# Loading projection weights as float32 on the SyncE queue, with casts on the engines, in an eight-core attention and expert kernel

## The chip, the cores and the metric

One Trainium2 chip, eight cores. Every core takes 2 of the 16 sequences and computes all of the layer for them; the cores exchange nothing. The time is the device time of the slowest core in microseconds. An "engine" is one of TensorE (PE, with PEld for its weight loads), VectorE (DVE), ScalarE (ACT), GpSimd (POOL) and SyncE (SP, which only issues DMAs here).

## The reference, cut to what matters

```python
# x: [16, 2048, 1024], 16 heads of 64
h = rmsnorm(x, g_attn)
q = l2norm(h @ Wq); k = l2norm(h @ Wk); v = h @ Wv
alpha = sigmoid(h @ Wg)
# per token: S = alpha*S + k (x) v ;  o = S q
x1 = x + o @ Wo
h = rmsnorm(x1, g_ffn)
y = layernorm(x + x1 + silu(h @ w1) * (h @ w2) @ w3)
# mixture layer: in each group of 16 tokens, each of 64 expert slots takes
# the token with the largest logit, applies f1, relu, f2, and gives it back
out = layernorm(y + mixture(y, controller, f1, f2, bias))
```

All inputs are float32. The kernel multiplies in bf16.

## The kernel before, in words

A core has 4096 tokens: 32 row tiles of 128 tokens, or 8 token tiles of 512. The program has three phases: attention (`tensor_A`, `vector_A`, ...), the feed-forward layer (`_B`) and the mixture layer (`_C`). There is no scheduler: each engine has its instructions in a list written by hand, and semaphores order them across engines.

Phase A runs over slots `s`, 0 to 36. In slot `s` the program projects for token tile `t = s // 4`: gate, query and key for two blocks of 128 columns (two heads each), and the values of one row tile. `fproj` multiplies a block of `WG`, `WQ` or `WK` (stationary, 8 matmuls of 128x512) into a PSUM bank; `vproj` multiplies 128 tokens with one half of `WV`. The slot's order on TensorE is: gate twice, query, key, a sum of squares for the query, query, key, values first half, the transposes of row tile `s + 4`, values second half. From slot 4 on the same slot also does the recurrence of row tile `s - 4`, and from slot 5 on the output projection with `WO` of row tile `s - 5`.

ScalarE turns the gate into an exponential and a logarithm (`expu`, `lnu`), evicts query, key and values (`qcopy`, `kcopy`, `vcopy`), and takes the exponentials of the norms (`expqk`). VectorE scans the gate (`scan`), adds it to the norms (`dqk`), scales the next row tile (`xnorm`), and evicts its transposes with the column `gacol` (`hevict`). GpSimd computes the inverse root (`rinv`) and multiplies query and key with their scales (lines 1404 and 1407), two of each per slot.

Rows and weights come in by GpSimd's queue, as DMAs that read float32 and write bf16 (`xpload`, `wload`): four row tiles, block 0 of the gate, query and key weights (256 columns), half of the value weights, two more row tiles; then GpSimd waits for the constants, computes four inverse roots, and issues the rest, up to `WO` and the controller. SyncE issues nine DMAs of constants, all on the semaphore `d_const`; TensorE, VectorE, ScalarE and GpSimd wait for all nine before their first work other than the squares. The last of them, `fbias`, has 4096 elements of 4 bytes each at its own place. The banks `P0` and `P1` go round: gate into P0 and P1, query P0, key P1, query P1, key P0, values P1 twice. So the next slot's gate waits for evictions only.

Of the kernel before, what the change touches and what calls it, by code (L numbers as in the profile page):

```python
# [27 lines left out]
NS = TOK // 128  # L28
# [19 lines left out]
def build_nc():  # L48
# [27 lines left out]
    def sb_in(stack):  # L76
# [36 lines left out]
    XN = [sbt("XN%d" % i, [128, D], BF16) for i in range(2)]  # L113
    QT = [QT0, sbt("QT1", [128, NHP, TW], BF16)]
# [8 lines left out]
    OT = [sbt("OT%d" % i, [128, NHP, 128], BF16) for i in range(2)]  # L123
    X2 = [PREG[:, i * D:(i + 1) * D] for i in range(2)]
# [72 lines left out]
        "d_const d_xp0 d_xp1 d_xw0 d_xw1 d_wg0 d_wg1 d_wg2 d_wg3 d_wqk0 d_wqk1 d_wqk2 d_wqk3 "  # L197
        "d_wv d_wv1 d_wo d_s20 d_s21 d_ss0 d_ss1 "
# [11 lines left out]
    NCONST = len(CN) + 3  # L210
# [7 lines left out]
    def xwcount(n):  # L218
        return 32 if n >= NS - 4 else 16 * (n // 2 + 2)

    def xbuf(n):
        if n < 8:
            return (XP[0][:, :], XP[1][:, :], XW[0], XW[1], X2[0], X2[1], XS[0], XS[1])[n]
        return XP[n % 2][:, :]

    def xsem(n):
        return ("d_xp0", "d_xp1", "d_xw0", "d_xw1", "d_xu0", "d_xu1", "d_xv0", "d_xv1")[n] if n < 8 else "d_xp%d" % (n % 2)

    def xcount(n):
        return 16 if n < 8 else 16 * (n // 2 - 2)  # L230
# [30 lines left out]
    def tensor_A(e):  # L261
        P0, P1, PSS, PTR, PS0, PS1, PO, PU = PK
        PTB = PKB[3]
        e.wait_ge(S["d_const"], 16 * NCONST)
# [13 lines left out]
        for s in range(NSLOT):  # L278
# [11 lines left out]
            def fproj(bank, wt, wsem, h, done):  # L290
                if s < 4:
                    e.wait_ge(S["d_%s%d" % (wsem, h // 2)], 16 if wsem == "wg" else 32)
# [5 lines left out]
            def vproj(bank, half):  # L298
                if s == 0:
                    e.wait_ge(S["d_wv1" if half else "d_wv"], 16)  # L300
# [84 lines left out]
            def ssq(h):  # L385
                e.wait_ge(S["s_sq"], h + 1)
                if h > 0:
                    e.wait_ge(S["s_lk"], h)
# [12 lines left out]
            if pj:  # L401
# [4 lines left out]
                fproj(P0, WG, "wg", 2 * j, "p_g")  # L406
                if s > 0:
                    e.wait_ge(S["s_v"], 2 * s)
                fproj(P1, WG, "wg", 2 * j + 1, "p_g")
# [8 lines left out]
            if pj:  # L418
                e.wait_ge(S["s_u"], 2 * s + 1)
                fproj(P0, WQ, "wqk", 2 * j, "p_q")  # L420
                e.wait_ge(S["s_u"], 2 * s + 2)
                fproj(P1, WK, "wqk", 2 * j, "p_k")
# [15 lines left out]
            if pj:  # L438
                ssq(2 * s)
                e.wait_ge(S["s_k"], 2 * s + 1)  # L440
                fproj(P1, WQ, "wqk", 2 * j + 1, "p_q")
# [5 lines left out]
                fproj(P0, WK, "wqk", 2 * j + 1, "p_k")  # L447
# [28 lines left out]
            if pj:  # L476
# [1231 lines left out]
```

## Time and profile before

| what | us |
|---|---|
| three runs | 2155.18, 2183.37, 2188.3; median 2183.37 |
| the profiled execution, its own time | 2166.86 |
| its span, core 7, the slowest of eight (2134.4 to 2165.3) | 2165.3 |
| TensorE busy in the span | 1982.1 (92%) |
| VectorE / ScalarE / GpSimd busy | 1131.6 / 836.1 / 551.2 |
| granted clock of TensorE, core 7, as a share of 2.4 GHz | 0.980 |

The profiled execution is one more run; its own time is the span and the little that lies around it. Busy shares are averages over three phases with different limits, so what a change in the first slots is worth is read from the first slots. In the rows further down, PE is TensorE, DVE VectorE, ACT ScalarE, POOL GpSimd, SPq the queue of SyncE; L294 is line 294 of the kernel. An arrow in brackets names what ended the idle time before a row.

### The profile page before, as it was taken

The page shows a single profiled execution, that of the slowest core. Times are in us where ns is not written, and L with a number is a line of the kernel's source. Part 1 is how long each engine was busy: PE and PEld are TensorE (multiplying, and loading weights), DVE is VectorE, ACT ScalarE, POOL GpSimd, SP SyncE. Part 2 cuts the span into 40 slices and gives each one's busy share as a digit, 9 for nine tenths or more (in the row PEclk, how much of TensorE's full clock was granted, in tenths as well). Part 3 has the DMA queues.
Part 4 walks back from the last instruction along what each step waited for, and adds up shares of the span by engine and source line. Part 5 has one row for each costly group of instructions (what it writes and reads, how often), then busy time and mean ns, then how long its engine had stood idle before and what let it go on. Part 6 is the DMA issues. An engine that isn't in the chain of part 4 may idle for free.

```text
span 2165.3 us, 43667 instructions; the slowest of 8 cores (2134.4 to 2165.3 us)
## 1 busy us (share of the span) xinstructions
PE 1982.1 (92%) x14624; PEld 963.3 (44%) x14624; DVE 1131.6 (52%) x2023; ACT 836.1 (39%) x1518; POOL 551.2 (25%) x743
## 2 busy tenths in 40 slices
PE   1899999999999949899999999999999998948897
PEld 0344444444444424444444444444444446832232
DVE  1567787777778755332333333332424226735666
ACT  1676666666666521202011120202020105735665
POOL 3233433433433441200001000000000013424554
PEclk9999999999999979999999999999999999978999
DMA  8911221221221269991706244010100044255654
GB/s 91 147 25 41 45 55 41 47 53 41 50 51 31 59 96 148 157 132 31 98 30 75 63 52 86 12 49 12 35 26 27 15 142 162 81 138 88 118 115 131
DMA packets 109174, 156.79 MB, mean 72 GB/s; under 512 B 19312, under 2 KB 60912, under 8 KB 107936
## 3 DMA queue, kind: packets, MB, share of 16 engines
q0 software_dynamic: 53424, 68.33, 23.4%
q1 hardware_dynamic: 55536, 85.68, 14.7%
q8 instruction: 126, 2.06, 0.4%
q14 instruction: 88, 0.72, 0.1%
HBM read 172.49 MB, written 59.24 MB: 107 GB/s over the span
## 4 chain that ended last, share of the span: by engine, by line
PE 72%; DMA 10%; issue 5%; DVE 5%; ACT 3%; POOL 2%; SPq 2%; DVEq 0%; ACTq 0%; POOLq 0%
PE PK L520 13%; PE PK L526 13%; PE PK L294 12%; PE PK L593 11%; PE PK L302 5%; PE PK L312 4%; PE PK L652 3%; DMA XSL<-xsd 3%; PE PK L707 2%; DMA W<-w 2%; DMA fbias<-fb 1%; PE PK L636 1%; DMA F<-pmd 1%; SPq L1633 1%; DVE BF L789 1%
## 5 line engine op out<-in xcount | busy, mean ns | idle before, releaser
L1263 ACT ACTIVATE SL<-PK 128x512 bf16<-128x512 f32 (+1 forms) x176 | 105.0, 597 | 781.0 <-PE PK L520 752.0
L946 DVE TENSOR_TENSOR UB<-SL,PK 128x512 bf16<-128x512 bf16 x168 | 115.5, 688 | 404.3 <-PE PK L526 403.5
L520 PE MATMUL PK<-H,W 128*128 128x512 bf16 x1344 | 319.4, 381 | 6.5 <-DMA xsd<-permreg 6.0
L526 PE MATMUL PK<-H,W 128*128 128x512 bf16 x1344 | 318.2, 380 | 0.0
L593 PE MATMUL PK<-W,UB 128*128 128x512 bf16 x1408 | 306.5, 379 | 5.9 <-DVE ZB L1006 3.9
L593 PEld LDWEIGHTS PK<-W,UB 128*128 128x128 bf16 x1408 | 137.2, 98 | 170.7 <-issue 6.9
L526 PEld LDWEIGHTS PK<-H,W 128*128 128x128 bf16 x1344 | 131.7, 98 | 159.5 <-issue 1.6
L520 PEld LDWEIGHTS PK<-H,W 128*128 128x128 bf16 x1344 | 128.1, 98 | 154.4 <-issue 11.7
L1404 POOL TENSOR_TENSOR QT<-QR,EQ 128x512 bf16<-128x512 bf16 x64 | 74.5, 1164 | 421.7 <-ACT EQ L1186 421.7
L294 PE MATMUL PK<-HT,WQ 128*128 128x512 bf16 x512 | 121.2, 379 | 2.3 <-ACT KR L1156 2.2
L302 PE MATMUL PK<-WV,HT 128*128 128x512 bf16 x512 | 123.2, 384 | 0.0
L312 PE MATMUL PK<-WO,OT 128*128 128x512 bf16 x512 | 123.0, 384 | 0.0
L294 PE MATMUL PK<-HT,WK 128*128 128x512 bf16 x512 | 120.9, 379 | 0.0
L294 PE MATMUL PK<-HT,WG 128*128 128x512 bf16 x512 | 118.3, 385 | 1.6 <-DVE HT L750 1.6
L1006 DVE TENSOR_TENSOR ZB<-PK,XSL 128x512 f32<-128x512 f32 x64 | 44.2, 690 | 142.1 <-PE PK L593 112.7
L1292 ACT CAST SE<-PK 128x512 bf16<-128x512 f32 x160 | 84.6, 593 | 68.0 <-PE PK L652 65.4
L1332 POOL TENSOR_SCALAR stats<-stats 128x1 f32<-128x1 f32 x32 | 7.2, 225 | 399.4 <-ACT HN L1254 399.4
L1425 POOL TENSOR_SCALAR RS<-BAG 128x1 f32<-128x1 f32 x32 | 7.1, 221 | 375.0 <-DVE BAG L1017 375.0
L1301 ACT CAST IB<-PK 128x512 bf16<-128x512 f32 x140 | 73.2, 588 | 63.8 <-PE PK L689 63.3
L836 DVE TENSOR_TENSOR SS<-TS,EE 128x256 bf16<-128x256 f32 x128 | 83.9, 656 | 13.3
L689 PE MATMUL PK<-F,permreg 128*32 128x512 bf16 x1024 | 73.6, 404 | 16.4 <-issue 7.7
L782 DVE TENSOR_SCALAR UF<-UF 128x512 f32<-128x512 f32 x64 | 37.8, 591 | 92.2 <-ACT UF L1132 92.2
(157 smaller groups left out, 3114.0 us busy)
## 6 DMA issues: line engine op xcount, KB each, us to landing
W<-w POOLq DMA_DIRECT2D x10, 1024.0 KB, 56.7
y<-OU SPq DMA_DIRECT2D x18, 512.0 KB, 9.9
x2d<-permreg SPq DMA_DIRECT2D x32, 256.0 KB, 2.0
xsd<-permreg SPq DMA_DIRECT2D x32, 256.0 KB, 2.0
X2L<-x2d SPq DMA_DIRECT2D x32, 256.0 KB, 3.4
XSL<-xsd SPq DMA_DIRECT2D x32, 256.0 KB, 3.1
f1d<-f POOLq DMA_DIRECT2D x4, 2048.0 KB, 24.7
f2d<-f POOLq DMA_DIRECT2D x4, 2048.0 KB, 44.3
```

Of the source, the lines that this page charges most:

```text
L294: i = e.matmul(bank[:, :], wt[:, kc, h * 128:(h + 1) * 128], ht[:, kc, :], start=(kc == 0), stop=(kc == NKC - 1))
L302: i = e.matmul(bank[:, :], ht[:, kc, j * 128:(j + 1) * 128], WV[:, kc, half * 512:(half + 1) * 512], start=(kc == 0), stop=(kc == NKC - 1))
L312: i = e.matmul(bank[:, :], OT[w % 2][:, kc, :], WO[:, kc, half * 512:(half + 1) * 512], start=(kc == 0), stop=(kc == NKC - 1))
L520: i = e.matmul(PK[b1][0:rows, :], W1[:, kc, mc * 128:mc * 128 + rows], H2[t % 2][:, kc, :], start=(kc == 0), stop=(kc == NKC - 1))
L526: i = e.matmul(PK[b2][0:rows, :], W2[:, kc, mc * 128:mc * 128 + rows], H2[t % 2][:, kc, :], start=(kc == 0), stop=(kc == NKC - 1))
L593: i = e.matmul(PZ[half][:, :], UB[:, kc, a * 128:(a + 1) * 128], W3[:, kc, half * 512:(half + 1) * 512], start=(kc == 0), stop=(kc == FC - 1))
L689: i = e.matmul(PK[2 * (k % 3) + half][q * 32:(q + 1) * 32, :], BD[p % 2][:, 4 * b + q, :], F2v[b // 2][:, (4 * b + q) % 8, half * 512:(hal ...
L836: e.tensor_tensor(SS[g][(cc + 1) % 3][:, :, :], TS[g][:, :, :], EE[mt % 2][:, 2 * mj + c + 1, 4 * g:4 * g + 4].rearrange("p a -> p a ()") ...
L946: e.tensor_tensor(UB[:, mc, :], SL[k % 2][:, :], PK[b2][:, :], ALU.mult).then_inc(S["v_u"], 1)
L1263: e.activation(SL[k % 2][0:rows, :], PK[w12bank(t, mc)[0]][0:rows, :], AF.Silu).then_inc(S["s_silu"], 1)
L1292: e.copy(SE[it % 2][:, 4 * hb:4 * hb + 4, :, a * 8:(a + 1) * 8], PK[(0, 2, 6)[n % 3] + hb][:, :].rearrange("p (k e g) -> p k e g", e=16, g ...
L1404: e.tensor_tensor(QT[t % 2][:, h % 8, :], QR[h % 2][:, :], EQ[:, :], ALU.mult).then_inc(S["g_q"], 1)
```

## The change

It does four things.

1. The projection weights are loaded by SyncE as float32 into five buffers `FS` of 128 x 8 x 256 (they lie where later slots keep other tiles), in 16 jobs of 256 columns: G0 Q0 K0 G1 Q1 K1 ... K3 V0 V1 V2 V3. An engine casts each into its bf16 tile: VectorE Q0 to Q3, V0 and V2, ScalarE G0, V1 and V3, GpSimd the other seven. A job from the sixth on waits until the buffer's last content has been cast. A projection waits for the cast, not for the DMA.
2. The first eight row tiles are loaded by SyncE as float32 into `XF`, between the weights; later ones come by GpSimd as before.
3. TensorE leaves out the value products in slots 0 to 3 and does those of the four row tiles at the end of slot 3, alternating banks P1 and P0; ScalarE evicts them there.
4. The constants are on three semaphores: `cols`, `ident` and `gacol` (which all engines wait for at the start), `bdm` and `maskc` (before the first sum of squares and the first mask), and the rest, issued last, before slot 32. `WO` and the controller are issued by GpSimd in slot 4, when all casts are done.

```diff
+    WJOBS = tuple((m, b) for b in range(4) for m in ("G", "Q", "K")) + tuple(("V", b) for b in range(4))
+    VCASTS = (("Q", 0), ("Q", 1), ("Q", 2), ("Q", 3), ("V", 0), ("V", 2))
+    SCASTS = (("G", 0), ("V", 1), ("V", 3))
+    GCASTS = (("K", 0), ("G", 1), ("K", 1), ("G", 2), ("K", 2), ("G", 3), ("K", 3))
...
 def fproj (TensorE)
-                    e.wait_ge(S["d_%s%d" % (wsem, h // 2)], 16 if wsem == "wg" else 32)
+                    e.wait_ge(*wcast(m, h // 2))
...
 TensorE, end of the slot
+            if s == 3:
+                for jj in range(4):
+                    if jj == 0:
+                        e.wait_ge(S["s_q"], 2 * s + 2)
+                    else:
+                        e.wait_ge(S["s_v"], 2 * jj - 1)
+                    vproj(P1, 0, jj)
+                    if jj == 0:
+                        e.wait_ge(S["s_k"], 2 * s + 2)
+                    else:
+                        e.wait_ge(S["s_v"], 2 * jj)
+                    vproj(P0, 1, jj)
...
 VectorE
+        def vcast(m, b):
+            src, dst, sem, n = wjob(m, b)
+            e.wait_ge(sem, n)
+            e.tensor_copy(dst, src).then_inc(S["v_cw"], 1)
...
+            if s < 3:
+                vcast("Q", s + 1)
             if s + 4 < NS:
                 hevict(s + 4)
+            if s == 3:
+                vcast("V", 0)
+                vcast("V", 2)
...
 ScalarE, end of the slot
             if pj:
-                vcopy(1)
                 expqk(2 * s + 1)
+            if s == 3:
+                scast("V", 1)
+                scast("V", 3)
+                for jj in range(4):
+                    vcopy(0, jj)
+                    vcopy(1, jj)
...
 GpSimd, after the key product
+                    if s < 3 and h == 2 * s:
+                        gcast("G", s + 1)
+                        gcast("K", s + 1)
...
 SyncE
+        def wfload(j):
+            m, b = WJOBS[j]
+            if j >= 5:
+                e.wait_ge(*wcast(*WJOBS[j - 5]))
+            e.dma_start(out=FS[j % 5][:, :, :], in_=dW["W" + m.lower()].rearrange("(k p) c -> p k c", p=128)
+                        [:, :, b * 256:(b + 1) * 256]).then_inc(S["d_fs%d" % (j % 5)], 16)
+        xfload(0)
         for k in ("cols", "ident"):
-            e.dma_start(out=CN[k][:, :], in_=dC[k]).then_inc(S["d_const"], 16)
+            e.dma_start(out=CN[k][:, :], in_=dC[k]).then_inc(S["d_c0"], 16)
+        xfload(1)
```

On TensorE, the end of slot 3 and the start of slot 4. `HT` is the normalised, transposed input, `WV` the value weights, `SK` the squares of the keys; L302 is `vproj`. Before:

```order
L294 MATMUL PK<-HT,WK 128x512 x8
L302 MATMUL PK<-WV,HT 128x512 x8
L389 MATMUL PK<-SQ,kbdm 128x512
L271 MATMUL PK<-kident,XN 128x128 x8
L394 MATMUL PK<-SK,kbdm 128x512
L302 MATMUL PK<-WV,HT 128x512 x8
L325 MATMUL PK<-kident,KT 128x128 x4
```

And in the changed kernel, where L328 is `vproj`:

```order
L319 MATMUL PK<-HT,WK 128x512 x8
L417 MATMUL PK<-SQ,kbdm 128x512
L296 MATMUL PK<-kident,XN 128x128 x8
L422 MATMUL PK<-SK,kbdm 128x512
L328 MATMUL PK<-WV,HT 128x512 x64
L351 MATMUL PK<-kident,KT 128x128 x4
```

The 64 value matmuls of four slots stand in one piece behind the last sum of squares; slots 0 to 2 have none.

On GpSimd, slot 0, before (`stats` is the inverse root of a row tile, `QT` and `KT` the scaled queries and keys):

```order
L1353 TENSOR_SCALAR stats<-stats 128x1
L1355 TENSOR_TENSOR stats<-stats,kcols 128x1
L1404 TENSOR_TENSOR QT<-QR,EQ 128x512
L1407 TENSOR_TENSOR KT<-KR,EK 128x512
L1404 TENSOR_TENSOR QT<-QR,EQ 128x512
L1407 TENSOR_TENSOR KT<-KR,EK 128x512
```

And in the changed kernel, where `FS` is a float32 buffer:

```order
L1429 TENSOR_SCALAR stats<-stats 128x1
L1431 TENSOR_TENSOR stats<-stats,kcols 128x1
L1473 TENSOR_TENSOR QT<-QR,EQ 128x512
L1476 TENSOR_TENSOR KT<-KR,EK 128x512
L1436 CAST WG<-FS 128x8x256
L1436 CAST WK<-FS 128x8x256
L1473 TENSOR_TENSOR QT<-QR,EQ 128x512
L1476 TENSOR_TENSOR KT<-KR,EK 128x512
```

Two casts now stand between the first key product and the second query product; slots 1 and 2 have the same. Ahead of slot 0 GpSimd had 14 weight DMAs of its own and that of `WO`, and now has one cast.

## Rows read from the trace of the kernel before

**Rows 1.** Windows by stage: busy us (x) per engine, clock, DMA share, GB/s

```profile
core 7: us, PE busy (x) PEld busy (x) DVE busy (x) ACT busy (x) POOL busy (x), PEclk, DMA share, GB/s
0.00:129.60 129.60, 71.94 (x340) 32.71 (x340) 48.05 (x89) 59.56 (x110) 42.83 (x59) 0.97 0.85 102
129.60:790.00 660.40, 634.03 (x5468) 309.51 (x5465) 511.71 (x1020) 414.70 (x783) 259.41 (x258) 0.99 0.23 47
```

**Rows 2.** Chain of waits, 0 to 135 us: start us, us, what

```profile
8.08 30.19 DMA fbias<-fb
...
50.56 9.69 PE PK L294 x32
```

**Rows 3.** Timeline, 0 to 60 us: start us, us, engine, line, op

```profile
8.98 1.06 ACT L1115 ACTIVATE XN<-XP 128x1024 bf16<-128x1024 bf16 x1
...
38.50 0.22 POOL L1353 TENSOR_SCALAR stats<-stats 128x1 f32<-128x1 f32 x1 [29.93 <-DMA fbias<-fb]
...
39.55 0.48 DVE L745 TENSOR_SCALAR XN<-XP,stats 128x1024 bf16<-128x1024 bf16 x1 [1.08 <-POOL stats L1355]
...
50.56 6.22 PE L294 MATMUL PK<-HT,WG 128*128 128x512 bf16 x16 [1.58 <-DVE HT L750]
```

**Rows 4.** Timeline of TensorE, slots 0 to 4

```profile
71.75 1.01 PE L271 MATMUL PK<-kident,XN 128*128 128x128 bf16 x8 [4.83 <-DVE XN L745]
...
72.98 3.55 PE L302 MATMUL PK<-WV,HT 128*128 128x512 bf16 x8
76.37 3.62 PE L294 MATMUL PK<-HT,WG 128*128 128x512 bf16 x16
...
94.06 3.62 PE L294 MATMUL PK<-HT,WG 128*128 128x512 bf16 x16
...
111.75 3.62 PE L294 MATMUL PK<-HT,WG 128*128 128x512 bf16 x16
...
129.66 3.62 PE L294 MATMUL PK<-HT,WG 128*128 128x512 bf16 x16
```

**Rows 5.** Windows of TensorE: its busy time, granted clock, DMA share, GB/s

```profile
72.00:77.00 5.00, 5.00 (x20) 0.57 1.31 163
90.00:100.00 10.00, 8.68 (x46) 1.00 1.11 151
```

**Rows 6.** DMA issues: count, KB each, median us to landing

```profile
F<-f1d SPq DMA_DIRECT2D x4, 2048.0 KB, 10.0
...
gacol<-ga SPq DMA_DIRECT2D x1, 4.0 KB, 7.4
```

**Rows 7.** Timeline of GpSimd, slots 0 and 2

```profile
71.19 1.32 POOL L1407 TENSOR_TENSOR KT<-KR,EK 128x512 bf16<-128x512 bf16 x1
...
109.43 1.15 POOL L1407 TENSOR_TENSOR KT<-KR,EK 128x512 bf16<-128x512 bf16 x1
```

**Rows 8.** Timeline of VectorE, end of slot 2

```profile
108.64 1.23 DVE L750 TENSOR_TENSOR HT<-PK,gacol 128x1024 bf16<-128x1024 bf16 x1 [1.25 <-PE PK L271]
109.83 1.29 DVE L812 SCALAR_TENSOR_TENSOR LQ<-LQ,BF 128x512 f32<-128x512 f32 x1
111.05 0.68 DVE L815 SCALAR_TENSOR_TENSOR LK<-LK,BF 128x512 f32<-128x512 f32 x1
```

**Rows 9.** Single lines: ns min/median/max; groups by form: busy us, mean ns

```profile
L1022 DVE TENSOR_SCALAR Y<-ZB,BAG,RS x32: 811/812/990, 942.6 to 1801.6; 128x1024 bf16<-128x1024 f32 x32
...
L782 DVE TENSOR_SCALAR UF<-UF x64: 426/461/1754, 54.9 to 755.0; 128x512 f32<-128x512 f32 x64
...
L1115 ACT ACTIVATE XN<-permreg x4: 1046/1047/1054, 67.8 to 113.5; 128x1024 bf16<-128x1024 bf16 x4
...
L1501 POOL COPY permreg<-IN 64x512 bf16<-64x512 bf16 x32 | 19.4, 607 | 8.1 <-DVE IN L1036 4.0 <-POOL permreg L1521 0.2 <-POOL RS L1514 0.2
...
L1521 POOL TENSOR_TENSOR F<-F,permtm 128x2048 bf16<-128x2048 bf16 x10 | 40.6, 4062 | 14.6 <-DMA F<-pmd 13.6 <-POOL permreg L1501 1.1
```

**Rows 10.** Timeline of SyncE's queue, mixture phase

```profile
2007.34 4.54 SPq L1633 DMA_DIRECT2D permreg<-pmd  x8
```

More of the change, by code:

```diff
@@ L113, in build_nc @@
     XN = [sbt("XN%d" % i, [128, D], BF16) for i in range(2)]
+    sf = contextlib.ExitStack()
+    sbt = sb_in(sf)
+    FS = [sbt("FS%d" % i, [128, NKC, 256], F32) for i in range(5)]
+    XF3 = sbt("XF3", [128, D], F32)
+    sf.close()
+    sbt = sb_in(sa)
     QT = [QT0, sbt("QT1", [128, NHP, TW], BF16)]
@@ L296, in fproj, with vproj @@
                 i.then_inc(S[done], 1)
-            def vproj(bank, half):
-                if s == 0:
-                    e.wait_ge(S["d_wv1" if half else "d_wv"], 16)
+            def vproj(bank, half, j=j):
+                if s == 3 and j == 0:
+                    e.wait_ge(*wcast("V", 2 * half))
+                    e.wait_ge(*wcast("V", 2 * half + 1))
                 for kc in range(NKC):
@@ L870, in vector_A @@
             if gl:
+                if s == LAG_G:
+                    e.wait_ge(S["d_c1"], 16 * 2)
                 amask(0)
@@ L1116, in xsq, with scast @@
                          accum_out=ST[:, n:n + 1]).then_inc(S["s_ss"], 1)
+        def scast(m, b):
+            src, dst, sem, n = wjob(m, b)
+            e.wait_ge(sem, n)
+            e.copy(dst, src).then_inc(S["s_cw"], 1)
         for n in range(4):
             xsq(n)
-        e.wait_ge(S["d_const"], 16 * NCONST)
+        e.wait_ge(S["d_c0"], 16 * 3)
+        scast("G", 0)
         for s in range(NSLOT):
@@ L1190, in expqk, with vcopy @@
                 e.activation(EK[:, :], LK[:, :], AF.Exp, scale=-0.5).then_inc(S["s_ek"], 1)
-            def vcopy(half):
-                e.wait_ge(S["p_v"], 2 * s + half + 1)
-                e.copy(VT[t % 2][:, j, half * 512:(half + 1) * 512], P1[:, :]).then_inc(S["s_v"], 1)
+            def vcopy(half, j=j):
+                e.wait_ge(S["p_v"], 8 * t + 2 * j + half + 1)
+                if s == 4 and half == 0:
+                    allcast(e)
+                e.copy(VT[t % 2][:, j, half * 512:(half + 1) * 512], (P1, P0 if s == 3 else P1)[half][:, :]
+                       ).then_inc(S["s_v"], 1)
             def ocopy(g):
@@ L1241, in scalar_A @@
                 ocopy(1)
+            if s >= 4 and pj:
+                vcopy(1)
             if pj:
-                vcopy(1)
                 expqk(2 * s + 1)
+            if s == 3:
[4 more added lines that the diff above has]
+                    vcopy(1, jj)
             if s + 5 < NS:
@@ L1395, in gpsimd_A @@
                 rinv(4)
+            if s == 4:
+                allcast(e)
             if LAG_G <= s < NS:
                 xwload(s - LAG_G)
+            if s == 4:
+                wload(WO, "Wo", "d_wo", 0, 1024)
+                e.dma_start(out=CTL[:, :, :], in_=dW["ctl"].rearrange("(c p) e s -> p c (e s)", p=128)
+                            ).then_inc(S["d_wo"], 16)
             if s == NS - 3:
```

124 lines of the change are left out of this document (76 added, 48 removed).

## The prediction

> **What bounds the kernel now.** I read the busy time by stage first [rows 1]. Up to 129.6 us (slots 0 to 3, token tile 0) TensorE works 71.9 of 129.6 us; from there to 790 us it works 634 of 660. So the program is bound by TensorE from slot 4 on, and only the head of 129.6 us has room. What the change does to the time is what it does to the moment at which slot 4 starts, since everything behind it keeps its order. That moment is the start of slot 4's gate projection, 129.66 us [rows 4].
>
> The chain of waits shows the head in two pieces [rows 2]: 30.2 us in which nothing runs until the last constant, `fbias`, has landed at 38.3 us, and then work. The timeline shows what hangs on it [rows 3]: GpSimd's first square root at 38.50, VectorE's first normalised row at 39.55, TensorE's first gate projection at 50.56, so 12.3 us from the landing to the first projection. ScalarE had its first squares at 8.98 already. Then slot 0 lasts 25.8 us (50.56 to 76.37), slots 1 and 2 17.7 us each (to 94.06 and 111.75), slot 3 17.9 [rows 4]. Slot 0 is long for a 4.83 us wait on the row of tile 1, and since the 8 value matmuls behind it took 3.55 us at a granted clock of 0.57, the 1.2 GHz level for most of that stretch, against 1.00 later [rows 5]: 1.9 us more than such 8 take elsewhere (3.62 us for 16 of the same size, less what overlaps).
>
> **The change, part by part.** The terms are made against the profiled execution, 2166.9 us (span 2165.3 and 1.6 around it).
>
> *Start, -29.1.* The engines now wait for three constants. SyncE issues row tile 0, two small ones, tile 1, then `gacol`, at some 0.4 us each. In before `gacol` took 7.4 us to land [rows 6]. Now two float32 tiles (1.05 MB) are ahead of it. The cast loads write 151 GB/s of bf16 [rows 5], so they read 302 GB/s, and 1.05 MB takes 3.5 us: data from 3 to 6.5 us, `gacol` behind it. I take 8.5 us; the ends are 6.5 (its own cost nothing) and 11. The same 12.3 us follow, and 0.7 for float32 rows: VectorE needs 0.81 us for 1024 float32 into bf16 [rows 9] against 0.48 [rows 3], and two of the four lie on the path. First projection 8.5 + 12.3 + 0.7 = 21.5, not 50.56. ScalarE's cast of the first gate block is over before it: 1 MB takes 3.5 us by the same rate, so behind the four rows G0, Q0 and K0 land at about 15, 19 and 22. If a landing were 6 us later, it would show here.
>
> *Slot 0, -1.7.* Without its value products TensorE is done with slot 0 sooner, but the wait for the row of tile 1 stays: the path runs over ScalarE, GpSimd and VectorE. New is GpSimd's order: the cast of the next gate block stands behind the first key product. That product ended at 72.5 [rows 7]; ScalarE's square ahead of it moves up by an eviction, 0.5. A float32 cast on GpSimd is not in the trace. Nearest: a copy of 64x512 bf16 in 0.61 us, so 2.4 for 2048 by four; the far end is the two-input product of 128x2048, 4.06 us [rows 9]; the low end 1.9, a little under the copy. I take 2.4. Slot 1 can start at 72.0 + 2.4 + 0.25 = 74.65, 24.1 us after slot 0.
>
> *Slots 1 and 2, +2.6.* Slot 2 began at 94.06 and its first key product ended at 110.58 [rows 7], 16.5 us in; that path (gate, ScalarE, scan, query, key) is not touched. The cast of G and the hand-over make it 16.4 + 2.65 = 19.0 against 17.7 before. So the 3.5 us of value products leave each slot and nothing is won: the wait for the gate block takes their place. Between the last key projection and this start TensorE has only two small products and a transpose, some 6 us nearly idle.
>
> *Clock, +5.7.* A gap of 4.8 us brought the low clock in before [rows 4, 5]. The gaps at the starts of slots 1, 2 and 3 are longer. I charge 1.9 us for each. Ends: 0 and 2.6 each (16 gate matmuls took 6.22 us at the very start against 3.62 [rows 3, 4]).
>
> *Slot 3, +21.5.* The value products of four slots, 64 matmuls at 0.216 us, are 13.8 us in one piece, and wait for casts of V0 and V1. VectorE's eviction of the last row of tile 1 ends 15.8 us into a slot [rows 8], 0.5 sooner now. Then two casts on VectorE: 0.81 us for 1024 and 0.43 for 512 elements give 1.6 for 2048 [rows 9], so 3.2, ends 2.4 and 4.4; then two products of 0.68, an exponential of 0.6, and on ScalarE two casts of 2.1 each (twice 1.05 for 1024 [rows 9]); the first opens the value products: 15.3 + 3.2 + 1.4 + 0.6 + 2.1 + hand-overs = 23. With 13.8, the clock's 1.9 and the last eviction slot 4 starts 39.4 us in, against 17.9.
>
> *Loads behind, 0.* The last V block is asked for when G3 has been cast, near 88 us, and two blocks then take 9 us; they are wanted near 105. `WO`, once issued at 56 us, is now issued in slot 4: 2.1 MB at 151 GB/s is 14 us, and its first use is in slot 5, about 30 us later (slots there last 23.6 us [rows 1]). If that cover were gone, 5 to 10 us would be lost once. The last four constants are used from slot 32 on.
>
> Sum: -29.1 - 1.7 + 2.6 + 5.7 + 21.5 = -1.0 us.
>
> A rule that speaks against the change: slot 2's query term took 1.29 us on VectorE beside GpSimd's key product, 0.68 for the term next to it [rows 8]. The Trainium skill, SBUF — State Buffer, "Who interferes with whom", says that a VectorE instruction with two SBUF inputs contends with GpSimd's reads, and that in a two-port mode the one that comes second is fully blocked for the other's whole instruction. The row agrees. By that rule each GpSimd cast can hold up VectorE's two terms of the second head.
>
> What this could cost is worked out from rows: two casts of 2.4 from 110.6 on would hold the last term until 115.4, where it ended at 111.7 [rows 8]; most lies under TensorE's wait, about 1.3 us per slot do not, 4 in three. It is in the upper end and in rival C.
>
> **Base.** The profile took 2166.9; the runs shown are 2155.2, 2183.4 and 2188.3, whose median is 16.5 above it. No row says which is nearer the next runs, so I put the sum on the median of all four, 2175.1: forecast 2174.
>
> **Rivals.**
>
> B. The clock stays up, and constants are early: -7.6 for the four clock terms, -1.5 for GpSimd casts of 1.9, -2 at the start. Sum -12: 2163. For it: TensorE isn't wholly idle in the gaps. Against: 4.8 us were enough in slot 0.
>
> C. Slower by GpSimd: its casts take 4.06 us as the product of 2048 elements does, in slots 0, 1, 2: +4.9; with the port's 4 more the sum is +8: 2183. It is the cast's length that decides: beyond 2.8 us each the change is slower than before. For it: GpSimd's products take 1.15 us for 512 [rows 7]. Against: a copy has one input.
>
> D. Slower by data: SyncE's queue doesn't reach the rate. Eight row pieces, 0.52 MB, took 4.5 us to issue [rows 10], 9 us per MB; 18 MB of weights and rows then end near 173, slot 4 starts near 190, +60: 2235. It decides from 5.2 us per MB, when K1 is late for slot 0's cast (21.5 + 24 us, 6.5 MB behind the first rows). Against: `f1d` blocks of 2.1 MB land in 10.0 us on that queue [rows 6].
>
> The Trainium skill, DMA: Bandwidth & Descriptors, "Specifications", gives about 358 GB/s of HBM per core, and line rate for pieces from 512 bytes; these have 1024. An estimate by it is 2.9 us per MB and rules D out. The sum by it would be the same, as loads don't bind.
>
> E. The change doesn't do what it says: if `gacol` behind two tiles landed past 20 us, the gain at the start would be 17, the sum +11: 2186. Only traffic on one queue speaks for it.
>
> **How the numbers follow.** Forecast 0.46, B 0.27, C 0.18, D 0.03, E 0.03, the rest 0.03 for mixtures. All but D are differences of at most 12 us, 0.6%, far within the 2% that a measurement of this kernel can tell from no change. Faster by over 2% (44 us) would need slot 4 to start at 86 us: the first projection at 21.5 and TensorE's bare work of four slots, some 60 us, end near 82, so 0.03 with all accidents of the runs. Slower by over 2%: D and a little, 0.04. Same: 0.93. The range: the unknown terms span -12 to +11; on the lowest run shown this gives 2143, on the highest 2199; I draw it in by a little at each end, 2145 to 2197.
>
> **What would show it.** Right: the first gate projection at 19 to 25 us; starts of slots 1, 2 and 3 released by a GpSimd cast of 2 to 3 us; a granted clock well under 1 at each; no wait of any cast for its load after slot 0; slot 4 at 122 to 135 us, and stages behind it as long as before. The steps that carry most: slot 3 at 39 us instead of 18, and the start 29 us sooner. Wrong: slot periods under 17 us (GpSimd not on the path), casts that wait for DMA, a projection that waits for `WO`, or a slot 4 before 115 us.

## The result, and the profile after

| what | us |
|---|---|
| changed kernel, median of 22 runs | 2181.54 (2161.83 to 2366.49) |
| kernel before, 22 runs beside them | 2161.18 (2152.55 to 2470.21) |
| ratio of the two | 1.0078, interval 1.0053 to 1.0103 |
| the profiled execution of the changed kernel, slowest span | 2182.74, 2181.1 |

The change made the kernel 0.8% slower where I had forecast no difference: inside the 2% that I called the limit of a measurement, but outside the interval of these runs. Ratios leave out runs in which a whole die ran at a clock far below the others, and counts of pairs of cores, further down, leave out pairs whose mean clock was under 0.93.

The first slots went as forecast. TensorE on core 2, one line for each slot's gate (L319), then the value products (L328), in the timeline of the changed kernel:

```profile
22.90 5.16 PE L319 MATMUL PK<-HT,WG 128*128 128x512 bf16 x16 [1.58 <-DVE HT L800]
...
46.55 5.28 PE L319 MATMUL PK<-HT,WG 128*128 128x512 bf16 x16 [2.29 <-POOL WG L1436]
...
67.42 5.09 PE L319 MATMUL PK<-HT,WG 128*128 128x512 bf16 x16 [3.63 <-POOL WG L1436]
...
87.98 5.05 PE L319 MATMUL PK<-HT,WG 128*128 128x512 bf16 x16 [3.55 <-POOL WG L1436]
...
111.86 15.42 PE L328 MATMUL PK<-WV,HT 128*128 128x512 bf16 x64 [6.87 <-ACT WV L1180]
...
128.10 3.61 PE L319 MATMUL PK<-HT,WG 128*128 128x512 bf16 x16 [0.60 <-ACT VT L1261]
```

This answers to [rows 4]. The first projection begins at 22.90 (50.56 before), and the gates of slots 1, 2 and 3 are released by GpSimd's cast after 2.3 to 3.6 us of idle time. Each takes 5.1 to 5.3 us, not 3.62, since the clock has fallen. Slot 3 takes 40.1 us, and slot 4 begins at 128.10, against 129.66 before. Those are two single cores; the mean is 128.8 us for the eight cores of before and 128.8 for cores 0 to 5 of the changed kernel, so the head as a whole is as long as it was.

The constant and the casts, on the same core: the DMA issue, then the single lines (ns min/median/max). L1436 is GpSimd's cast, L789 VectorE's, L1180 ScalarE's, L866 the key's norm term on VectorE.

```profile
gacol<-ga SPq DMA_DIRECT2D x1, 4.0 KB, 6.4
```

```profile
L1436 POOL CAST WK<-FS x4: 1889/2347/2347, 25.2 to 87.8; 128x2048 bf16<-128x2048 f32 x4
```

```profile
L789 DVE CAST WQ<-FS x4: 1218/1218/2169, 22.6 to 82.2; 128x2048 bf16<-128x2048 f32 x4
```

```profile
L1180 ACT CAST WV<-FS x2: 1882/1887/1892, 109.8 to 111.6; 128x2048 bf16<-128x2048 f32 x2
```

```profile
L866 DVE SCALAR_TENSOR_TENSOR LK<-LK,BF x8: 680/693/2372, 36.4 to 108.5; 128x512 f32<-128x512 f32 x8
```

The cost is elsewhere, and not on every core. The view by core:

```profile
core 2: 2149.0 us, clock 0.973
...
core 6: 2181.1 us, clock 0.961
core 7: 2170.7 us, clock 0.960
```

Cores 6 and 7 are 33 and 22 us behind the mean of the others (2138.9 to 2160.7, mean 2148.3). The windows say where; first core 6, then core 2 (TensorE's granted clock is the third number from the right, ahead of DMA share and GB/s):

```profile
100.00:120.00 20.00, 11.04 (x38) 4.17 (x38) 8.20 (x9) 10.50 (x15) 6.19 (x5) 0.60 0.19 14
120.00:140.00 20.00, 19.26 (x96) 8.29 (x97) 2.94 (x6) 7.62 (x13) 3.21 (x5) 0.81 0.17 23
...
200.00:250.00 50.00, 49.06 (x371) 23.19 (x377) 35.07 (x64) 27.59 (x51) 17.59 (x18) 0.81 0.20 43
250.00:300.00 50.00, 48.95 (x401) 24.05 (x408) 39.23 (x78) 31.43 (x60) 18.09 (x18) 0.97 0.21 44
```

```profile
100.00:120.00 20.00, 10.94 (x48) 4.45 (x47) 7.24 (x8) 11.11 (x16) 5.12 (x5) 0.74 0.24 16
120.00:140.00 20.00, 18.48 (x131) 8.69 (x129) 7.91 (x19) 10.04 (x18) 3.26 (x5) 1.00 0.44 57
...
200.00:250.00 50.00, 48.77 (x407) 23.58 (x406) 40.25 (x79) 31.85 (x60) 21.14 (x20) 1.00 0.24 49
```

TensorE is equally busy in both, but on core 6 it is granted 0.81 of full speed from 97 us, in slot 3, until about 259 us (with 14 us at 0.50 in between, around its wait for the value weights), and finishes fewer matmuls in each window: 371 against 407 in 50 us. That is a third level beside full and half; the rows of before show none of it.

I call such a piece, some 160 us at 0.81 on both cores of a pair (0 and 1, 2 and 3, 4 and 5, 6 and 7), a long stretch. In the 22 runs of the changed kernel pairs of cores whose mean clock is at 0.970 or above (56) have a mean span of 2149.2 us, those one stretch lower (26, near 0.961) 2170.8, those two lower (4, near 0.947) 2200.4. The slowest core decides the time, so one pair in four is enough. 18 of the 22 runs had one: runs whose worst pair had one stretch took 2169.1 to 2189.7 us (14 runs), with two 2203.3 to 2210.2 (4), and the three without any 2161.8 to 2171.4. Of the 22 runs of before beside them 10 lie between 2152.5 and 2157.4, where there is no room for one.

### The profile page after: what moved, and what is told of

Read it like the earlier page. It is cut to its first block, busy times and chain, and to the rows that moved or that the text cites. A ratio compares the mean times of both kernels' runs of the same rounds, so it can differ in the third digit from the quotient of the medians.

```text
span 2181.1 us, 43487 instructions; the slowest of 8 cores (2138.9 to 2181.1 us)
## 1 busy us (share of the span) xinstructions
PE 1995.1 (91%) x14383; PEld 972.2 (45%) x14624; DVE 1151.9 (53%) x2029; ACT 843.8 (39%) x1521; POOL 552.3 (25%) x728
## 4 chain that ended last, share of the span: by engine, by line
PE 70%; DMA 9%; DVE 7%; issue 7%; ACT 3%; POOL 2%; SPq 2%; DVEq 0%; ACTq 0%; POOLq 0%; another core or an unknown queue 0%
PE PK L565 13%; PE PK L571 12%; PE PK L319 11%; PE PK L638 10%; PE PK L328 5%; PE PK L338 4%; PE PK L697 3%; DMA XSL<-xsd 3%; DMA F<-pmd 2%; DMA W<-w 2%; PE PK L752 2%; DVE BF L840 1%; SPq L1736 1%; PE PK L681 1%; DVE AM L872 1%
## 5 line engine op out<-in xcount | busy, mean ns | idle before, releaser
L319 PE MATMUL PK<-HT,WG 128*128 128x512 bf16 x489 | 125.0, 406 | 14.5 <-POOL WG L1436 10.8
L328 PE MATMUL PK<-WV,HT 128*128 128x512 bf16 x499 | 126.1, 400 | 9.0 <-ACT WV L1180 6.7
L319 PE MATMUL PK<-HT,WQ 128*128 128x512 bf16 x500 | 123.0, 389 | 3.4 <-ACT KR L1221 1.9
L319 PE MATMUL PK<-HT,WK 128*128 128x512 bf16 x488 | 122.3, 389 | 0.9
L833 DVE TENSOR_SCALAR UF<-UF 128x512 f32<-128x512 f32 x64 | 42.9, 670 | 98.3 <-ACT UF L1197 98.3
L319 PEld LDWEIGHTS PK<-HT,WG 128*128 128x128 bf16 x512 | 51.3, 103 | 74.5 <-issue 34.4
## 6 DMA issues: line engine op xcount, KB each, us to landing
f1d<-f POOLq DMA_DIRECT2D x4, 2048.0 KB, 21.6
```

What stands on the lines that cost most here:

```text
L319: i = e.matmul(bank[:, :], wt[:, kc, h * 128:(h + 1) * 128], ht[:, kc, :], start=(kc == 0), stop=(kc == NKC - 1))
L328: i = e.matmul(bank[:, :], ht[:, kc, j * 128:(j + 1) * 128], WV[:, kc, half * 512:(half + 1) * 512], start=(kc == 0), stop=(kc == NKC - 1))
```

## The experiments

There were five sets of runs: e1 to e4, e5 to e8, f1 to f4, g1 to g4, h1 and h2. They ran on four chips (g on that of e5 to e8), each set beside runs of the kernel before. Besides the ratio I use two readings that separate the two effects. *Clean* is the mean span of the pairs without a long stretch, by their mean clock; it shows what a kernel does itself. Clean pairs of one kernel spread by 3 to 6 us around their mean (standard deviation), so a mean of 20 or more is good to about 1 us and one of 6 to 10 to about 2. The *share* is how many of the pairs have one or two stretches. Four pairs whose clock lies between the groups are in neither. Pairs of one run are not independent of each other, so small differences between shares prove little.

### First set: what draws the stretch

Theory T: the interruptions of TensorE at the starts of slots 1 to 3 do. R: what costs time is the work of the first slots itself. L: the float32 loads draw the stretch.

**e1_consts.** The kernel before with the constants in three groups alone.

```diff
-        e.wait_ge(S["d_const"], 16 * NCONST)
+        e.wait_ge(S["d_c0"], 16 * 3)
...
+        e.wait_ge(S["d_wo"], 32)
+        for k in ("bdP", "tie"):
+            e.dma_start(out=CN[k][:, :], in_=dC[k]).then_inc(S["d_c2"], 16)
...
```

> Part 4 of the change alone, on the kernel before: constants in three groups (the third after the weights are in), all loads still by GpSimd's casting DMAs. Three theories are tested by these runs. Theory T: the first slots cost as much as they gain, and what makes the changed kernel slower is a stretch at a granted clock of 0.81 on one pair of cores, which follows from TensorE's interruptions at the starts of slots 1 to 3. Rival R: the slowdown is the work of the first slots itself (slot 3 above all). Rival L: the low clock follows from the float32 loads at 300 GB/s on all cores. All three expect the first gate projection near 22 us instead of 50, slots 1 and 2 at 17.7 us, slot 4 near 102 us and a ratio of 0.987 to 0.990 to the kernel before. T and L expect no stretch at 0.81 beyond what the kernel before shows. If the weights came late instead, slots would wait for DMAs and the gain would be under 10 us.

Ratio 0.9919 (0.9887 to 0.9951). Clean 2114.5 (8 pairs) against 2142.7 of before (23): -28.2; the forecast for the start was -29.1. It would be more but for the long stretches, share 14 of 22 (before 31 of 54). Core 0 in the windows:

```profile
20.00:40.00 20.00, 15.89 (x65) 6.53 (x63) 8.38 (x17) 10.75 (x20) 9.42 (x12) 1.00 1.15 151
40.00:60.00 20.00, 13.42 (x49) 5.41 (x50) 8.79 (x18) 8.33 (x17) 6.48 (x8) 0.78 1.26 156
60.00:80.00 20.00, 18.52 (x74) 7.88 (x76) 8.53 (x15) 13.56 (x26) 5.46 (x6) 0.81 1.22 146
```

The 1.00 of the first window misses the low clock of the first gate, which took 5.65 us and not 3.62; the record of the clock begins with its first rise, near 26 us. There are no waits for casts here, yet the stretch begins at 52 to 53 us, on six cores. It comes 4 to 6 us behind a rise of the clock that before has too, the one that ends the wait of slot 0 for the row of tile 1. So neither the interruptions of T nor the loads of L are needed for a stretch. But before has them as often (31 of 54), so this run does not say whether either adds any.

**e2_vend.** The kernel before with the value products of tile 0 at the end of slot 3 alone.

```diff
+            if s == 3:
+                for jj in range(4):
...
+                    vproj(P1, 0, jj)
...
+                    vproj(P0, 1, jj)
```

> Part 3 of the change alone, on the kernel before: value products of tile 0 in one piece at the end of slot 3, loads and constants as before. By the rows of slot 2, ScalarE and VectorE need some 15.8 us per slot without the evictions of values, so slots 1 to 3 take 15.8 each, 64 matmuls of 13.8 us follow, and slot 4 starts near 134 us instead of 129.7: 4 us later. T: TensorE's gaps of 2 to 3 us per slot are shorter than in the changed kernel; if they let the clock fall, a pair of cores at 0.81 appears in some runs and the ratio is 1.004 to 1.010, else 1.001 to 1.003. R: 1.002. L: never 0.81 from this part, 1.002.

Ratio 1.0111 (0.9997 to 1.0225), an interval that reaches 1; clean +8.5 (15 pairs), share 9 of 24, no more than before's. On core 7 slot 4 starts at 139.16, so the piece costs twice what I expected. There the value piece is 15.6 us, while slots 1 and 2, which have given theirs up, take 17.0 and 17.4 (17.7 before). The clock falls to half at the start of each slot here too, though no cast is waited for: 5.2 us for 16 gate matmuls.

**e3_early.** The changed kernel with GpSimd's casts ahead of the first query product (in slot 0 the cast of K stays behind the first key product).

```diff
+            if s < 3:
+                gcast("G", s + 1)
+            if 0 < s < 3:
+                gcast("K", s + 1)
...
-                    if s < 3 and h == 2 * s:
-                        gcast("G", s + 1)
-                        gcast("K", s + 1)
+                    if h == 0:
+                        gcast("K", 1)
```

> The changed kernel with GpSimd's casts of the next gate block (and the key block in slots 1 and 2) ahead of the slot's first query product, where GpSimd is idle for some 9 us, not behind the key product. T: the waits of 2.3 to 4.8 us for the gate block go, slots 1 and 2 take 16 to 17.5 us instead of 21, slot 4 starts 10 us sooner (near 118), the clock falls less often at slot starts, and the stretch at 0.81 becomes rarer: ratio 0.990 to 0.997. R: -10 us against the changed kernel, ratio near 1.003. L: the stretch at 0.81 stays as often as in the changed kernel.

Ratio 1.002 (0.9955 to 1.0084), clean 2141.8 (20 pairs), 0.9 below before; share 22 of 42, as before's within the scatter. On core 1:

```profile
43.92 4.83 PE L319 MATMUL PK<-HT,WG 128*128 128x512 bf16 x16
...
63.95 5.05 PE L319 MATMUL PK<-HT,WG 128*128 128x512 bf16 x16
...
82.90 3.61 PE L319 MATMUL PK<-HT,WG 128*128 128x512 bf16 x16
...
107.07 16.00 PE L328 MATMUL PK<-WV,HT 128*128 128x512 bf16 x64 [7.01 <-ACT WV L1180]
```

The gates wait for no cast any more, and slot 4 starts at 123.90. So GpSimd's place in the order did cost time, half of what was expected: slots 1 and 2 are 19 to 20 us long and not 16 to 17.5.

**e4_vslots.** The changed kernel with the value weights loaded by two casting DMAs of GpSimd at the start, and the value products back in their slots.

```diff
+        wload(WV, "Wv", "d_xv0", 0, 512)
+        wload(WV, "Wv", "d_xv1", 512, 1024)
...
```

> The changed kernel with part 3 undone: the value weights come by two casting DMAs of GpSimd at the start, value products are back in their slots, gate, query and key weights still come as float32 and are cast. T: TensorE has value products between its last key projection and the next gate, so it waits only 1 to 2 us for the gate block, the clock stays up, no pair at 0.81; slots 1 to 3 take 19 us each, slot 4 starts near 105 us, ratio 0.986 to 0.992. R: the same time from the head. L: the loads are as dense as in the changed kernel, so the stretch at 0.81 stays and the ratio is near 0.996.

Ratio 1.0146 (1.0103 to 1.019), a miss. Clean 2133.9 (8 pairs), 8.8 below before, so the kernel itself is better; but 22 of 30 pairs have a stretch, nine of them two. The first gate is at 33.28 on core 2, and slot 4 starts at 121 to 123 us and not near 105. The 4 MB of value weights are now loaded beside the rows and the first blocks; that they are what delays these was not tested by itself.

### Second set: the changed kernel beside its neighbours

**e5_after.** The changed kernel, unedited.

> The changed kernel as it is, beside the next three. Theory K (the change itself brings the stretches of about 160 us at a granted clock of 0.81, by the rises from 0.5 to 1.0 that it adds at the starts of slots 1 to 3): among pairs of cores the share with at least one such stretch (mean clock of the pair under about 0.968) is at least 0.15 above that of the kernel before in the same runs, and the ratio is 1.006 to 1.012. Rival S (the stretches come with the chip and the hour, whatever the kernel): the shares agree within 0.1, and the ratio is that of the pairs without one, 6 us of 2150, 1.002 to 1.004.

Ratio 0.9997 (0.9972 to 1.0022), below the forecasts of both theories: on this chip the loss is gone. The stretches are hardly there (2 of 46 pairs); the four profiles of this set show short pieces at 0.81 of 4 to 12 us instead, on cores 4 to 7 alone. On cores 0 to 3, clean 2149.5 (22 pairs) against 2145.3 (44): +4.2.

**e7_fill.** The changed kernel with fillers on TensorE, into an unused bank.

```diff
+            if s in (1, 2, 3):
+                fill(20)
...
+            if s < 3:
+                fill(8)
```

`fill(n)` is n matmuls of 256 columns; the 20 stand ahead of the gate, the 8 ahead of the transposes.

> The changed kernel with idle-time filler on TensorE in slots 1 to 3: 20 matmuls of 256 columns ahead of the gate projection and 8 ahead of the transposes, into a bank that nobody reads; they only take idle time. Both theories: the 0.5 stretches at the starts of slots 1 to 3 go, each slot is 1.5 to 2 us shorter, slot 4 starts 5 to 6 us sooner (123 to 125 instead of 128 to 131), pairs without a 0.81 stretch end 5 us sooner than those of the changed kernel. Theory K: the share of pairs with a 0.81 stretch falls to that of the kernel before, ratio 0.997 to 1.000. Rival D (dense work beside the casts and loads draws it, and more so without pauses): the share rises and it sets in 25 to 40 us after the first matmuls, ratio 1.003 to 1.010.

Ratio 0.9985 (0.9959 to 1.0011), clean 2145.8 (22 pairs), 3.7 below the changed kernel's; with the two pairs of lowest clock, which are left out of it, 2146.8 and 2.7. Core 0:

```profile
67.94 3.61 PE L319 MATMUL PK<-HT,WG 128*128 128x512 bf16 x16 [1.48 <-POOL WG L1443]
...
87.03 3.61 PE L319 MATMUL PK<-HT,WG 128*128 128x512 bf16 x16 [1.48 <-POOL WG L1443]
...
125.96 3.61 PE L319 MATMUL PK<-HT,WG 128*128 128x512 bf16 x16 [0.60 <-ACT VT L1268]
```

With fillers the gates of slots 1 to 3 run at the full clock: 3.61 us each (3.62 in slot 1, at 48.42) against 5.1 to 5.3. That shows the clock term and its size, 1.5 us each. Ahead of slots 2 and 3 the clock no longer falls. In slot 0 it still does, from 41 to 48 us on this core, but it is back up when the gate of slot 1 begins.

**e8_warm.** e1_consts with fillers on the identity between the first transposes.

```diff
+        for _ in range(24):
+            e.matmul(PU[:, 0:128], CN["ident"][:, :], CN["ident"][:, :], start=True, stop=True)
         for n in range(4):
             xtr(n)
+            for _ in range(14):
+                e.matmul(PU[:, 0:128], CN["ident"][:, :], CN["ident"][:, :], start=True, stop=True)
```

> The kernel before with the constants in three groups alone (2149.86 in an earlier session, where three of four pairs of cores showed the 0.81 stretch from 25 us after the first matmuls) with filler on TensorE between the first transposes, so that the clock has risen before the first gate projection. If the stretch is drawn by the rise under projections, it goes: pairs at 2108 to 2125, ratio 0.980 to 0.985. If it is drawn by the start of work on all cores, it stays on half of the pairs or more and sets in some 25 us after the first matmul: ratio 0.990 to 0.994.

Ratio 0.9862 (0.9829 to 0.9895), the fastest version; clean 2121.7 (12 pairs), 23.6 below before. The first gate runs at the full clock, 3.61 us for 16 on core 1 where it took 6.22 in [rows 3]. On a chip without long stretches the run does not tell its theories apart.

**e6_consts_vend.** Before with the constants in groups and the value products at the end: the changed kernel without float32 loads and casts.

> The kernel before with the constants in three groups and the value products of tile 0 at the end of slot 3, weights and rows still by GpSimd's casting DMAs: the changed kernel without its float32 loads and casts. First gate projection 22, slots 0 to 2 at 17 to 20 us each, slot 4 at 107 to 112, 20 us sooner than in the changed kernel, pairs without a 0.81 stretch at 2120 to 2135. Theory K: fewer stretches than the changed kernel has, ratio 0.985 to 0.990. Rival S: as many as its neighbours in the session, ratio 0.988 to 0.997.

Ratio 0.9909 (0.9873 to 0.9945), clean 2127.9 (12 pairs): -17.4. Slot 4 starts at 111 to 116 us. So the value piece costs 9 to 11 beside the constants, and the float32 loads and casts the other 21.6 up to the changed kernel.

### Third set, on a chip with long stretches

**f1_after**, the changed kernel again:

> The changed kernel again, unedited, on whatever chip it is given. Pairs of cores without any stretch at a granted clock of 0.81: mean of their two spans 2.5 to 6 us above that of the kernel before (4.2 beside e7_fill, on cores 0 to 3). Theory S (the chip decides whether, and how long, a stretch at 0.81 lasts): on a chip with stretches of 160 us, the kernel before has them in the same share of pairs as this one, within 0.1, ratio 1.001 to 1.004; on a chip with none or short ones, the same ratio. Theory K (the change draws them, where a chip has the long ones): share 0.15 or more above that of before, ratio 1.005 to 1.012, on such a chip alone.

**f2_fill**, with the fillers of e7_fill:

> The changed kernel with the fillers in slots 1 to 3 again. Pairs without a 0.81 stretch 3.7 us below the changed kernel's (mean of the two spans), as measured in e7_fill. On a chip with long stretches: by theory K as many of them as the kernel before has, ratio 0.998 to 1.001; if what draws them is the density of work in the first slots instead, more than the changed kernel, ratio over 1.005.

**f3_warm**, as e8_warm:

> Constants in three groups alone, with fillers between the first transposes. On a chip without long stretches 0.985 to 0.988, as in e8_warm. On a chip with long ones: 0.992 (as the same kernel without fillers had there) if all that counts is that the projections begin with all cores at once at 22 us; 0.982 to 0.987 if a clock that rose under lighter work spares the stretch.

**f4_early_fill**, the casts of e3_early and the fillers together:

> The changed kernel with GpSimd's casts of G and K moved ahead of the slot's first query product and the fillers: if the two gains add, 7.5 (early casts) and 3.7 (fillers), pairs without a 0.81 stretch end 11 us below the changed kernel's, 6 to 8 below before, ratio 0.996 to 0.998. If both fill the same gap, they end 7 to 8 below the changed kernel's, ratio 0.998 to 1.000.

| kernel | ratio, interval | clean (pairs) | share with a long stretch |
|---|---|---|---|
| before | 1 | 2143.0 (44) | 38 of 82 |
| f1_after | 1.0093, 1.0019 to 1.0167 | 2143.7 (10) | 21 of 31 |
| f2_fill | 1.0146, 1.0091 to 1.0202 | 2146.4 (6) | 18 of 24 |
| f3_warm | 0.9846, 0.9797 to 0.9895 | 2117.0 (27) | 17 of 45 |
| f4_early_fill | 1.0006, 0.9954 to 1.0058 | 2143.0 (19) | 33 of 52 |

Here the changed kernel itself is level with before and is yet slower, by its stretches: the first result again. The fillers took away the falls of the clock ahead of slots 2 and 3, and the share did not fall. Core 2 of f2_fill: first the pause that stayed, the wait for the row of tile 1 in slot 0, then windows:

```profile
42.16 1.01 PE L296 MATMUL PK<-kident,XN 128*128 128x128 bf16 x8 [5.16 <-DVE XN L802]
...
40.00:46.40 6.40, 4.24 (x24) 3.06 (x25) 5.99 (x5) 0.60 (x1) 6.40 (x5) 0.50 0.27 82
47.00:51.50 4.50, 4.15 (x22) 1.83 (x20) 2.01 (x2) 2.78 (x6) 4.35 (x5) 1.00 1.01 353
52.00:60.00 8.00, 7.19 (x28) 2.84 (x27) 5.33 (x14) 5.03 (x11) 0.11 (x1) 0.81 0.76 238
...
60.00:80.00 20.00, 16.91 (x84) 8.26 (x82) 11.99 (x21) 11.90 (x23) 10.10 (x8) 0.81 0.52 166
80.00:100.00 20.00, 16.92 (x84) 8.26 (x82) 10.46 (x18) 12.15 (x22) 10.74 (x9) 0.81 0.52 136
...
220.00:240.00 20.00, 20.00 (x186) 9.97 (x184) 15.99 (x33) 13.25 (x26) 6.89 (x8) 1.00 0.18 34
```

All six cores with a stretch there got it 4 to 5 us behind that rise, which before has too. So K (the change brings the stretches by the rises of the clock that it adds) missed its forecast for this run, and the rises at slots 2 and 3 are not needed for a stretch. They can still be one way in: in the two profiles of the changed kernel unedited in which cores had a stretch of 160 us in the head, the first result's and f1_after's, all six such cores got it 3 to 6 us behind a rise at 69 to 93 us, at the start of slot 2 or 3, which the kernel before does not have. K is open in this form.

f3_warm lies in the range that I gave for a clock risen under lighter work sparing the stretch, but its share, 17 of 45 beside 38 of 82, is not far enough down to show it. Early casts and fillers do not add: f4_early_fill is level with before in the clean pairs, as e3_early was. A second stretch comes in the feed-forward phase, as on core 7 of f1_after (from 919 us):

```profile
880.00:900.00 20.00, 20.00 (x135) 9.24 (x132) 7.09 (x13) 2.97 (x5) 2.12 (x1) 1.00 1.24 138
900.00:1000.00 100.00, 93.74 (x385) 40.48 (x384) 29.14 (x43) 10.82 (x19) 12.06 (x20) 0.81 0.85 136
```

Cores 0 to 3 of the same profile had something longer as well: 395 us at this level, from 27 us on for cores 2 and 3 and from 1727 us for cores 0 and 1, and 5 us after its end the next piece. On cores 0 and 1 it set in 765 us or more behind the last rise. What makes a piece 160 or 395 us long is open.

### Fourth and fifth set: which part, and where in the kernel before

**g1_before**, **g2_after**, **g3_consts_vend** (e6 again) and **g4_vend** (e2 again), on the second set's chip:

> The kernel before, unedited, profiled and timed as the next three are. Ratio 1 within 0.004 (how far two sets of runs of one program lie apart). On a chip with long stretches at 0.81, 0.4 to 0.6 of the pairs have one. Theory P (the projections' start draws it): of the pairs profiled it sets in in the first 100 us on as many as behind 860 us. Rival B (before draws its stretches in phase B alone, and what the changed kernel adds is those of the first slots): none in the first 100 us.

> The changed kernel, unedited. On a chip with long stretches: share of pairs with one 0.1 to 0.25 above that of g1_before, ratio 1.006 to 1.010. On a chip without: 1.000 to 1.003. If the share is that of before on a chip with long ones, the excess seen twice was chance or belongs to single chips.

> The changed kernel without its float32 loads and casts (weights and rows by GpSimd's casting DMAs). Pairs without a stretch 17 us below before (17.4 in e6_consts_vend), which is 18 to 21 below the changed kernel. If the float32 loads and the casts draw the stretches, its share is that of before and the ratio 0.990 to 0.993; if the early start or the value products at the end do, its share is that of g2_after and the ratio 0.994 to 0.999.

> The kernel before with the value products of tile 0 at the end of slot 3 alone. Pairs without a stretch 8 to 11 us above before, ratio 1.004 to 1.006 if its share of stretches is that of g1_before (9 of 24 pairs in e2_vend), 1.010 to 1.013 if the 16 us of value products in one piece draw more.

**h1_before** and **h2_after**, on a fourth chip:

> The kernel before, unedited. On a chip with long stretches at 0.81: 0.4 to 0.6 of the pairs of cores have one; by theory P some of them set in in the first 100 us, by rival B all of them behind 860 us. On a chip without: a ratio of 1 within 0.004 and no stretch.

> The changed kernel, unedited. On a chip with long stretches: theory K: a share 0.1 to 0.25 above that of h1_before and a ratio of 1.006 to 1.010; rival S: the same share, ratio 1.000 to 1.004. On a chip without: ratio 0.999 to 1.002, pairs 2 to 5 us above before.

| kernel | ratio, interval | clean (pairs) |
|---|---|---|
| before beside g1 to g4 | 1 | 2143.1 (105) |
| g1_before | 0.9989, 0.9953 to 1.0025 | 2143.8 (44) |
| g2_after | 0.9992, 0.9964 to 1.0019 | 2146.2 (48) |
| g3_consts_vend | 0.99, 0.9865 to 0.9936 | 2126.4 (32) |
| g4_vend | 1.0028, 0.9997 to 1.0058 | 2152.2 (48) |
| before beside h1 and h2 | 1 | 2146.2 (80) |
| h1_before | 1.001, 0.9968 to 1.0052 | 2144.9 (42) |
| h2_after | 1.0014, 0.9978 to 1.0051 | 2150.8 (48) |

By their clocks, hardly any pair has a long stretch on these chips (4 of 110 and 4 of 86 of before, none of 48 in g2_after or h2_after), and there the changed kernel is no slower. What the sets were meant for, a profile of before with its stretches, they could not give. They give the parts: constants and value piece -16.7, value piece alone +9.1, the whole change +3.1.

Where do the 3 us come from? On core 7, slot 4's gate and the last slot's, g1_before and then g2_after:

```profile
130.20 1.03 PE L294 MATMUL PK<-HT,WG 128*128 128x512 bf16 x4
...
751.34 1.89 PE L294 MATMUL PK<-HT,WG 128*128 128x512 bf16 x8
```

```profile
126.94 1.24 PE L319 MATMUL PK<-HT,WG 128*128 128x512 bf16 x5 [0.60 <-ACT VT L1261]
...
751.12 2.10 PE L319 MATMUL PK<-HT,WG 128*128 128x512 bf16 x9
```

Here slot 4 is 3.3 us earlier and the last slot 0.2: 621.1 us have become 624.2. Core 7 happens to start slot 4 earlier than the other cores, but the stretch between the two gates differs in the same way on every core: 620.7 to 621.1 us on the eight of g1_before, 623.8 to 624.2 on those of g2_after. On the mean slot 4 is 0.3 earlier and the last slot 2.7 later. In g3_consts_vend, without float32 loads and casts, it is 621.0 to 621.4, so these 3 us came with parts 1 and 2 of the change. The groups of eight slots (309 to 494 us, core 1) show it as idle time ahead of two lines, before and after:

```profile
L394 PE MATMUL PK<-SK,kbdm 128*128 128x512 bf16 x16 | 6.0, 378 | 0.4
L271 PE MATMUL PK<-kident,XN 128*128 128x128 bf16 x64 | 4.9, 218 | 1.4 <-DVE XN L745 0.8
```

```profile
L422 PE MATMUL PK<-SK,kbdm 128*128 128x512 bf16 x16 | 6.0, 378 | 0.7 <-ACT LQ L1239 0.4
...
L296 PE MATMUL PK<-kident,XN 128*128 128x128 bf16 x64 | 4.9, 218 | 1.6 <-DVE XN L795 1.2
```

That is 0.5 us in eight slots, some 1.7 of the 3 us in all 27. Why these two come a little later was not tried.

## Why the prediction was wrong

**What held.** The head, term by term, on core 2 of the changed kernel:

| term | forecast | measured |
|---|---|---|
| `gacol` landed | 8.5 | 9.5 |
| first projection | 21.5 | 22.9 (21.3 to 24.5 over cores and sets) |
| slot 0 | 24.1 | 23.7 |
| slots 1, 2, with the clock | 20.9 each | 20.9, 20.6 |
| slot 3, with the clock | 41.3 | 40.1 |
| slot 4 starts, against 129.66 | 128.7 | 128.10 |
| GpSimd's cast | 2.4 | 2.35, 1.89 when alone |
| VectorE's, ScalarE's cast | 1.6, 2.1 | 1.22 (one of six 2.17, one 1.90), 1.89 |
| a gate at the low clock | +1.9 | +1.5 |

Two errors cancel in it: the start was won 1.4 us less, and the casts of V were shorter. Of the parts by themselves, the constants agree: -28.2 (e1) for -29.1. The value piece by itself was forecast to cost 4 us and cost 8.5 to 9.1 (e2, g4); the slots before it did not get as short as I had thought. The rule on the shared port, The Trainium skill, SBUF — State Buffer, "Who interferes with whom", shows in the row of L866: 2.37 us beside GpSimd's cast, 0.69 otherwise. It cost nothing that can be seen in slot 4's start, which came 0.6 us sooner than forecast on this core. Rivals B and C had the head at 12 us less and 8 more; D and E (a late load, a late constant) did not happen.

**What failed** is the step "stages behind it as long as before", under "Loads behind, 0". It was wrong twice, first on the cores that decide the time, then, by less, on all.

First, by a term that the sum lacks: the clock behind slot 4. I priced only the half level, at the starts of slots 1 to 3, since the rows of before show only that. A long stretch costs a pair 20 to 29 us, by kernel and set, and a second one some 30 more (f set, before: 2143.0, 2167.7 with one, 2199.1 with two), as much as the largest terms of the sum. On cores 6 and 7 of the profile it puts the end at 2170.7 and 2181.1. The Trainium skill, TensorE: Matmul & The Clock Gate, "Seeing it yourself", has a note on a peak-current limiter that takes a whole die to 13/16 of the clock within about 5 to 20 us of a third core on it starting dense matmuls, and holds it while the load lasts. The level agrees: 13/16 is the 0.81 of the rows. The rest differs, and the measurement decides: here it takes pairs of cores, with the other pair of the die at 1.00 (cores 4 and 5 in this profile), it sets in at 97 us, 75 us after the projections began, and it lets go after some 160 us although TensorE is as busy as before (98% of the time from 119 to 259 us and behind it, core 6). I should have made it a rival.

Second, by 3 us of small waits in slots 6 to 31, on every core, which came with the float32 loads and casts (g1, g2 and g3, above).

**Why the changed kernel has more of them** is settled in part. Shown: where there are hardly any long stretches (g, h and e5), the change costs nothing that the ratio can tell (0.9992, 1.0014, 0.9997), with 3 to 5 us in the clean pairs. Where there are (the first result, f1), it is 0.8 to 0.9% slower, with the share at 21 of 31 against 38 of 82. The interruptions of slots 1 to 3 are not needed for one (e1, f2), and nothing shows that an early start alone adds any (e1 has 14 of 22 beside 31 of 54, f3 17 of 45 beside 38 of 82). Open: over the two chips with stretches, the kernels with float32 loads and casts (e3, e4, f1, f2, f4) have them on 116 of 179 pairs, 0.65; those with GpSimd's casting DMAs (before, e1, e2, f3) on 109 of 227, 0.48. That points to the loads and casts, but most of it is one chip: 0.67 against 0.43 in the f set, 0.61 against 0.54 in the first. g3 against g2 was to test it, but ran on a chip without stretches. So it is shown that the stretches make the changed kernel slower where it has them; it is not shown what in the change brings more of them, and the excess itself rests on the first result and the f set. Where before has its own was not seen either.

**The base.** The forecast of 2174 stood on a median of four runs, 2175.1; before itself was at 2161.2 beside the changed kernel. Part of the spread between 2155 and 2188 can be runs with and without a pair at 0.81: in the f set runs of before whose worst pair had one stretch took 2171.6 to 2193.9 us. It cannot be all, as runs without one took 2149.8 to 2184.8 beside g and h (medians 2157.8 and 2159.1). For the three runs of the table in "Time and profile before" no clock by core is on record.

## What to carry to other kernels

Read the clock and span of every core before a difference under 1% is explained: with one slowest core in eight, a change can win its path and lose the maximum. Compare cores that had the same clock. A change in several parts is worth taking apart: the constants in groups alone, with a few filler matmuls between the first transposes, give 0.985 to 0.986, while the other parts gave back all of that (changed kernel 0.9992 to 1.0093).

## What the runs showed of the hardware

- A granted clock of 0.81 on pairs of cores, for 159 to 163 us from onset to end. In the profiles of the first result, e1 to e4 and f2 to f4 each onset came 3 to 7 us behind a rise from 0.5 to 1.0, in the first 100 us or between 870 and 916 us. f1_after is the exception, with pieces of 395 us, one of them 765 us behind the last rise. On the chip of e5 to e8 the same programs had pieces of 3.5 to 12 us at that level, and only on cores 4 to 7.
- 128x2048 float32 into bf16: 1.22 us on VectorE (2.17 beside GpSimd's product and cast), 1.89 on ScalarE, 1.89 to 2.88 on GpSimd.
- With filler matmuls in the pauses ahead of slots 2 and 3 the granted clock stayed at 1.00 there, and the gates behind them ran in 3.61 us (e7_fill, core 0).
